# Two tiles each of experts 0 and 1 computed inside the last batch's tail

### What is the reference?

```python
x = x + xattn(layernorm(x), ctx, ctx, Wq, bq, Wk, bk, Wv, bv, We, be)
xf = layernorm(x).reshape(2048, 256)
probs = softmax(xf @ router_w + router_b)
top_w, top_idx = top_k(probs, 2)
comb = sum(top_w[..., None] * one_hot(top_idx, 8), axis=1)
for e in range(8):
    h = gelu(xf @ expert_up[e].T)                  # exact gelu
    output += comb[:, e:e+1] * (h @ expert_down[e].T)
x = x + output
```

### Which lines change?

When the first three batches are routed, the first 256 slots of experts 0 and 1 are read from the map and four indirect DMAs gather those rows. TensorE, ScalarE and VectorE compute these two times two tiles between the steps of the last batch: the weights are the stationary operand, 256 tokens are the moving one, so the up product comes out already turned, and no turn of the gelu's result is needed. GpSimd adds the four results to `out`. Of the two experts' counts, 256 (or what they have, if it is less) is taken off before the tile table is made, and the places of the later tokens start at 256; the table's columns of both experts start at slot column 2. `rows` of the last batch is filled with zeros at the start, and its store waits for the early gathers. The diff, cut to its core:

```diff
-        q_h, q_l = sb("q_h", [P, KD, L], F32R), sb("q_l", [P, KD, L], F32R)
-        kbd_h, kbd_l = sb("kbd_h", [P, KD, 8, S], F32R), sb("kbd_l", [P, KD, 8, S], F32R)
+        qk_h, qk_l = sb("qk_h", [P, 2, KD, L], F32R), sb("qk_l", [P, 2, KD, L], F32R)
+        q_h, q_l = qk_h[:, 0, :, :], qk_l[:, 0, :, :]
+        kbd_h, kbd_l = (part[:, 1, :, :].rearrange("p k (h s) -> p k h s", h=8) for part in (qk_h, qk_l))
...
+        x_early = [part.rearrange("p (t n) -> p t n", t=2) for part in
+                   (ctxT2[:, :, :, :].rearrange("p k b s -> p (k b s)")[:, 0:2 * XROW],
+                    v_all[:, :, :].rearrange("p b n -> p (b n)")[:, 0:2 * XROW])]
+        h_early = prob[:, :, :].rearrange("p i l -> p (i l)")
+        he_h, he_l = (part[:, :, :, :].rearrange("p a k l -> p (a k l)") for part in (qk_h, qk_l))
...
+            pool.wait_ge(v_se, 1)
+            pool.wait_ge(d_rows, 16 * (B - 1))
+            pool.wait_ge(d_zero, 64)
+            for e in range(2):
+                for t in range(2):
+                    g.indirect_dma_start(x_early[e][:, t, :], None, rows,
+                                         bass.IndirectOffsetOnAxis(se[:, 2 * e + t:2 * e + t + 1], 0),
+                                         bounds_check=T + P - 1).then_inc(d_early[e], 16)
             halves_rstd2(B - 1)
+
+            def add_early(e, t):
+
+                pool.wait_ge(a_ye, 2 * e + t + 1)
+                if e or t:
+                    pool.wait_ge(d_add, 32 * e + 16 * t)
+                g.indirect_dma_start(out, bass.IndirectOffsetOnAxis(se[:, 2 * e + t:2 * e + t + 1], 0),
+                                     xn[:, 2 * e + t, :], None,
+                                     bounds_check=T + P - 1, compute_op=ALU.add).then_inc(d_add, 16)
...
-            gather(0, 0, 0, col=0)
-            gather(1, 1, 0, col=1)
+            gather(0, 0, 0, col=2)
+            gather(1, 1, 0, col=3)
+            add_early(0, 0)
+            add_early(0, 1)
             pool.wait_ge(v_tab, 1)
             nt = pool.value_load(nt_i, min_val=MINT * NE, max_val=NT)
             gather(2, 0, 1)
+            add_early(1, 0)
             gather(3, 1, 1)
+            add_early(1, 1)
             add(0)
...
+            def x_high_early(e, bank):
+                act.wait_ge(p_xe, e + 1)
+                a.activation(xnT_h[:, e, :], bank, ACT.Identity).then_inc(a_xe, 1)
+
+            def gelu_early(e, b):
+                act.wait_ge(p_ue, 4 * e + b + 1)
+                o = slice(b * 512, (b + 1) * 512)
+                a.activation(he_h[:, o], bankC[:, b % 2, :], ACT.Gelu)
+                a.activation(h_early[:, o], bankC[:, b % 2, :], ACT.Gelu).then_inc(a_ge, 1)
+
+            def result_early(e):
+                act.wait_ge(p_de, e + 1)
+                for t in range(2):
+                    a.activation(xn[:, 2 * e + t, :], bankC[:, 2, t * D:(t + 1) * D], ACT.Identity,
+                                 scale=x_early[e][:, t, D + e:D + e + 1]).then_inc(a_ye, 1)
+
+            x_high_early(0, bankC[:, 2, :])
+            gelu_early(0, 0)
+            gelu_early(0, 1)
             x2_turn(B - 1)
+            gelu_early(0, 2)
+            gelu_early(0, 3)
             logit_copy(B - 1)
+            x_high_early(1, bankA[:, 0, :])
             router_exp(B - 1)
+            result_early(0)
+            for b in range(4):
+                gelu_early(1, b)
+            result_early(1)
...
+            def x_low_early(e, bank):
+                dve.wait_ge(a_xe, e + 1)
+                v.tensor_tensor(xnT_l[:, e, :], bank, xnT_h[:, e, :].bitcast(F32), ALU.subtract).then_inc(v_xe, 1)
+
+            def h_low_early(e, b):
+                dve.wait_ge(a_ge, 4 * e + b + 1)
+                o = slice(b * 512, (b + 1) * 512)
+                v.tensor_tensor(he_l[:, o], h_early[:, o], he_h[:, o].bitcast(F32), ALU.subtract).then_inc(v_he, 1)
+
+            dve.wait_ge(p_map, 8 * (B - 1) + 1)
+            v.tensor_scalar(se[:, :].rearrange("p (e c) -> p e c", e=2),
+                            bankM[:, 0:2 * COLS].rearrange("p (e c) -> p e c", e=2)[:, :, 0:2], c("spare"), None,
+                            ALU.add).then_inc(v_se, 1)
+            dve.wait_ge(p_tot, 1)
+            dve.wait_ge(v_less, 2)
+            v.tensor_scalar(less_r[:, 0:2], bankB1[0:32, 64:66], 2.0 * P, -1.0, ALU.min, ALU.mult).then_inc(v_less, 1)
+            dve.wait_ge(v_less, 3)
+            v.tensor_scalar(more_r[:, 0:2], less_r[:, 0:2].bitcast(F32), 2.0 * P, None, ALU.add).then_inc(v_less, 1)
             rden_split(B - 1)
             att(B - 1)
             att_low(B - 1)
+            x_low_early(0, bankC[:, 2, :])
             low01(B - 1)
             residual_norm2(B - 1)
+            for b in range(4):
+                h_low_early(0, b)
             logits(B - 1)
+            x_low_early(1, bankA[:, 0, :])
             router(B - 1)
             ranks(B - 1, bankB1)
...
+            for b in range(4):
+                h_low_early(1, b)
             dve.wait_ge(v_done, 1)
             v.tensor_reduce(ntile[:, :], big[:, :, :], AX_X, ALU.add).then_inc(v_done, 1)
             dve.wait_ge(v_done, 2)
...
+            v.tensor_scalar(tafter[:, :], te1[:, :], 2.5, 2.0, ALU.is_lt, ALU.mult).then_inc(v_turn, 1)
+            dve.wait_ge(v_turn, 1)
+            dve.wait_ge(v_done, 19)
+            v.tensor_tensor(pack[:, 1:2], pack[:, 1:2], tafter[:, :], ALU.add).then_inc(v_turn, 1)
...
+                    pe.wait_ge(v_less, 4)
+                    mm(everyone, one_r[0:32, :], less_r[:, :], start=False, stop=True, skip_group_check=True)
...
+                if last_batch:
+                    mm(counts[:, 0:LT * NE], one_r[0:32, :],
+                       more_r[:, :].rearrange("p (a e) -> p a e", a=1).broadcast_to([32, LT, NE]), start=False,
                        stop=False, skip_group_check=True)
...
+            def x_turn_early(e, bank):
+                pe.wait_ge(d_early[e], 32)
+                for k in range(KD):
+                    for t in range(2):
+                        o = (2 * k + t) * P
+                        last = nc.tensor.transpose(bank[:, o:o + P], x_early[e][:, t, k * P:(k + 1) * P], ident)
+                last.then_inc(p_xe, 1)
+
+            def up_early(e, b):
+                if b == 0:
+                    pe.wait_ge(v_xe, e + 1)
+                if e or b > 1:
+                    pe.wait_ge(a_ge, 4 * e + b - 1)
+                for m in (2 * b, 2 * b + 1):
+                    w = slice(m * P, (m + 1) * P)
+                    for k in range(KD):
+                        o = slice(k * 2 * P, (k + 1) * 2 * P)
+                        last = three(bankC[:, b % 2, (m % 2) * 2 * P:(m % 2 + 1) * 2 * P], up_w[:, 0, e, k, w],
+                                     up_w[:, 1, e, k, w], xnT_h[:, e, o], xnT_l[:, e, o], k == 0, k == KD - 1)
+                last.then_inc(p_ue, 1)
+
+            def down_early(e, t):
+                if e and t == 0:
+                    pe.wait_ge(a_ye, 2 * e)
+                out_ = bankC[:, 2, t * D:(t + 1) * D]
+                for m in range(KF):
+                    if t == 0 and m % 2 == 0:
+                        pe.wait_ge(v_he, 4 * e + m // 2 + 1)
+                    h = slice((2 * m + t) * P, (2 * m + t + 1) * P)
+                    mm(out_, he_h[:, h], dn_w[:, e, m, 0, :], start=(m == 0), stop=False)
+                    mm(out_, he_h[:, h], dn_w[:, e, m, 1, :], start=False, stop=False)
+                    last = mm(out_, he_l[:, h], dn_w[:, e, m, 0, :], start=False, stop=(m == KF - 1))
+                if t == 1:
+                    last.then_inc(p_de, 1)
+
             values(B - 1, range(4, 8))
             den_turn(B - 1)
             rden_turn(B - 1)
             spread(B - 1)
+            x_turn_early(0, bankC[:, 2, :])
             project_out(B - 1)
+            pe.wait_ge(v_w01, 4)
+            up_early(0, 0)
+            up_early(0, 1)
+            up_early(0, 2)
             x2_turn(B - 1)
+            up_early(0, 3)
             logits(B - 1)
+            x_turn_early(1, bankA[:, 0, :])
             logits_turn(B - 1)
+            down_early(0, 0)
+            down_early(0, 1)
             positions(B - 1, bankB1)
+            pe.wait_ge(v_w01, 8)
+            up_early(1, 0)
             pe.wait_ge(v_done, 1)
             slots(B - 1, 0)
+            up_early(1, 1)
             slots(B - 1, 1)
             mm(bankM[:, 0:P], zero_r[:, :], zero_r[:, :], start=False, stop=True, skip_group_check=True)\
                 .then_inc(p_fin, 1)
+            up_early(1, 2)
+            up_early(1, 3)
+            down_early(1, 0)
+            down_early(1, 1)
 
 
             def x_turn_f(t, ring, nth):
...
             nc.tensor.transpose(bankA[0:8, 1, 0:NTAB], pack[0:NTAB, :], ident[0:NTAB, 0:NTAB]).then_inc(p_tab, 1)
             pe.wait_ge(v_wlo, 8)
             x_turn_f(0, 0, 0)
+            pe.wait_ge(a_ge, 8)
             up_product(0, 0)
             x_turn_f(1, 1, 0)
```

(55 more changed lines are left out.)

### What does the profiler show before the change?

How to read it: one execution, slowest core, us unless ns; L and a number is a source line. 1 busy time by engine, 2 the same in 40 slices (tenths; PEclk the granted TensorE clock), 3 DMA queues, 4 the chain that set the end, 5 groups by cost and what they waited for, 6 DMA issues and landing times.

```text
span 464.5 us, 9448 instructions
## 1 busy us (share of the span) xinstructions
PE 396.3 (85%) x2154; PEld 315.9 (68%) x2155; DVE 244.7 (53%) x693; ACT 194.2 (42%) x356; POOL 166.0 (36%) x266
## 2 busy tenths in 40 slices
PE   3799897889988674499999899989898999999970
PEld 2575675666666452278888787878787888888860
DVE  3394768887789455723336437364554355333230
ACT  1265433333434312034437346556473464354430
POOL 2315022020301000224454554554546536545541
PEclk9799999998999955589999999999999999999995
DMA  8702010410401101711223627262736222222221
GB/s 277 279 2 90 1 47 0 139 45 1 137 0 54 39 0 48 244 29 24 49 34 93 168 34 215 46 204 48 211 81 173 42 36 46 34 38 42 46 34 11
DMA packets 24784, 36.49 MB, mean 79 GB/s; under 512 B 3136, under 2 KB 15872, under 8 KB 24768
## 3 DMA queue, kind: packets, MB, share of 16 engines
q1 hardware_dynamic: 17760, 26.44, 16.8%
q0 software_dynamic: 7008, 9.86, 13.4%
HBM read 27.04 MB, written 9.24 MB: 78 GB/s over the span
## 4 chain that ended last, share of the span: by engine, by line
PE 56%; issue 16%; DMA 7%; DVE 7%; POOL 5%; ACT 4%; POOLq 1%; ACTq 1%; SPq 0%; DVEq 0%
PE bankC L1385 10%; PE bankC L1106 7%; PE bankC L1108 7%; PE bankC L1107 7%; DMA xr<-rows,idx_g 5%; PE bankC L1386 5%; PE bankB L1363 5%; PE bankA L1355 2%; PE bankB L1106 2%; POOL idx_g L408 2%; PE bankA L1195 1%; PE bankM L1282 1%; POOL rstd L345 1%; PE bankB L1108 1%; PE bankB L1107 1%
## 5 line engine op out<-in xcount | busy, mean ns | idle before, releaser
L1385 PE MATMUL bankC<-dn_w,q_h 128*128 x288 | 104.7, 403 | 1.2 <-DVE q_l L1041 1.2
L1386 PE MATMUL bankC<-dn_w,q_l 128*128 x288 | 80.6, 280 | 0.0
L425 POOL DMA_INDIRECT out<-x2T,idx_s x36 | 58.0, 1612 | 21.3 <-issue 21.3
L1385 PEld LDWEIGHTS bankC<-dn_w,q_h 128*128 128x128 f32 x288 | 54.1, 188 | 12.4 <-issue 1.4
L1106 PE MATMUL bankC<-up_w,xnT_h 128*128 (+1 forms) x144 | 61.0, 424 | 0.9 <-DVE xnT_l L1035 0.9
L1048 DVE SCALAR_TENSOR_TENSOR x2T<-bankC,gate,x2T 128x256 f32<-128x256 f32 x36 | 17.4, 483 | 81.7 <-ACT x2T L614 63.2
L1108 PE MATMUL bankC<-up_w,xnT_l 128*128 (+1 forms) x144 | 57.9, 402 | 0.0
L1107 PE MATMUL bankC<-up_w,xnT_h 128*128 (+1 forms) x144 | 57.5, 399 | 0.0
L1386 PEld LDWEIGHTS bankC<-dn_w,q_l 128*128 128x128 f32 x288 | 54.2, 188 | 0.0
L609 ACT ACTIVATE raw<-bankC 128x512 f32<-128x512 f32 x72 | 43.1, 599 | 24.6 <-PE bankC L1108 24.6
L414 POOL DMA_INDIRECT xr<-rows,idx_g x38 | 42.6, 1120 | 22.3 <-issue 21.7
(11 more groups left out here) (215 smaller groups left out, 726.9 us busy)
## 6 DMA issues: line engine op xcount, KB each, us to landing
xall<-up SPq DMA_DIRECT2D x24, 256.0 KB
xall<-down SPq DMA_DIRECT2D x24, 256.0 KB
rows<-xr SPq DMA_DIRECT2D x4, 528.0 KB, 3.3
raw<-up SPq DMA_DIRECT2D x4, 512.0 KB, 4.5
raw<-down SPq DMA_DIRECT2D x4, 512.0 KB, 5.4
out<-xall SPq DMA_DIRECT2D x4, 512.0 KB, 2.8
xall<-x SPq DMA_DIRECT2D x1, 1536.0 KB, 8.5
cst<-const SPq DMA_DIRECT2D x1, 640.0 KB, 8.4
```

The source lines that it names most:

```text
L425: g.indirect_dma_start(out, bass.IndirectOffsetOnAxis(idx_s[:, 0:1], 0), y, None, bounds_check=T + P - 1, compute_op=ALU.add).then_inc(d_a ...
L1385: mm(bankC[:, 2, :], hT_h[:, o], wd, start=(m == 0), stop=False)
L1386: last = mm(bankC[:, 2, 0:D], hT_l[:, o], wd[:, 0:D], start=False, stop=(m == KF - 1))
```

### How long did it take before?

| what | value |
|---|---|
| time, median of 3 runs | 466.64 us (466.24 to 466.82) |
| the profiled execution's own time | 466.3 us |
| its span | 464.5 us |
| TensorE busy | 396.3 us (85%) |
| VectorE busy | 244.7 us (53%) |
| ScalarE busy | 194.2 us (42%) |
| GpSimd busy | 166.0 us (36%) |
| mean granted TensorE clock | 0.934 of full speed |

### Did it help?

Change in run time: -2.9%.

The changed kernel took 453.25 us, the median of five runs (451.33 to 456.9), against 466.64 us before (466.24 to 469.33). The ratio is 0.9708, with a 95% interval of 0.9664 to 0.9752. The profiled execution took 456.9 us with a span of 454.9 us, 3.6 us above its own median.

The account below looks back on a forecast made before the run. The prediction took the last batch's tail as a chain of short steps and the expert loop as bound by TensorE. It summed -26.7 + 11.5 - 2 = -17 us, less 1 or 2 for scatters: 451 us, range 443 to 460.

Parts of the forecast that it names:

- All of the 26.7 us are on the path: Expert loop: experts 0 and 1 lose two tiles each, four at 6.68 us, all counted as gain.
- The tail's 9.5 us net (11.5 less 2): Last batch's tail up to tile 0: early work adds about 11.5 us, faster up products give 2 back.
- ahead of the turn of the last batch's rows: Tail: early up products before the last batch's turn cost some 2 to 3 us.
- behind the slots: After the slots: rest of expert 1 and four subtractions of 0.68 us delay the first tile about 5 us.
- back in tile 0: Loop's first tile: its twelve up products no longer run at 0.43 us each, 2 us back.
- the gelu pairs ahead of the logit copy: ScalarE's order in the tail: paired passes of 0.60 us each before logit copy and softmax, another 3 us.
- Expert 0's down products: Tail: expected to cost little; no figure given.
- The clock: TensorE in the tail: unbroken work raises the granted clock from 0.50 by about 178 us.
- The danger that 192 products would run at the low clock: Tail: clock stays 0.50, 41 us of products go first, path grows 27 us, time near 467; chance of slower 0.04.
- One or two us for the four added scatters: GpSimd must issue them between the first gathers: another 1 or 2 us lost.

### Why the prediction came out near, with several steps wrong

The main cause of the gain is that four of 36 tiles left a loop that TensorE bounds. A tile took 6.68 us there, so 26.7 us went, and the work came back in the last batch's tail, where TensorE had been busy for half the time at the low clock, at a cost of 4.9 us: with the early tiles' work left out, and so their tokens not computed, the kernel took 447.37 us, with it 452.27 us on the same chip. The forecast was 451 us; 453.25 us were measured, then 452.27.

- **"All of the 26.7 us are on the path": wrong by 6.9 us.** From the first tile's turn (the second half of it) to the last one's the loop took 242.44 us before and 222.64 us after (203.94 to 446.38 us, and 210.14 to 432.78 in a second profiled execution of the changed kernel), which is 19.8 us less. The weights of the third expert are converted during expert 1's second tile. Before, expert 1 had four tiles, and two more hid the conversion. Now its second tile is its last, and TensorE waits 5.8 us for the third expert's weights and starts again at the low clock: 14.16 us between two turns, where the conversion cost 8.41 us before. With that one conversion a tile earlier the interval was 8.68 us and the time 448.11 us; with expert 1's four tiles left in the loop it was 8.61 us. Of the other 1.2 us, 0.5 are a gather for tile 3 that came late, and the rest is spread over the later conversions and tiles. I had counted how many tiles go, and had not asked what the tiles that go had been hiding.
- **The tail's 9.5 us net (11.5 less 2): too high by about 4 us.** By steps, the early work, left out against put in, cost 2.1 us ahead of the turn of the last batch's rows (forecast 2 to 3), 4.3 us behind the slots (forecast 5) and gave 1.9 us back in tile 0 (forecast 2). But the gelu pairs ahead of the logit copy were to cost 3 us. They took 1.96 us in the chain, and that step as a whole came out 0.4 us shorter, because the last batch's own turns and products ran at twice the rate. Expert 0's down products, forecast to cost little, cost 1.5 us. With a last 0.2 us won at the slots that makes 5.3 us by the profiles, near the 4.9 us of the measured times.
- **The clock: as forecast.** It was to be back by about 178 us; the early products fell from 0.21 to 0.12 us after 177 us. In the profile with the work left out it stayed at 0.50 up to 200 us. The danger that 192 products would run at the low clock in front of the last batch did not come about.
- **The rest of the tail, not forecast: 1.7 us.** With the early work left out the first turn was still at 205.59 us, against 203.94 before. That kernel keeps the early gathers and the cut of the counts; how its 1.7 us divide between them and the spread of single executions was not tried. In the profiles 1.3 us of it are there already at the last batch's last residual sum (175.32 against 174.00 us), and in the second profile of the changed kernel that sum starts 0.8 us earlier, at 174.55. So the first turn moved by 6.2 us in all, from 203.94 to 210.14 us, and not by the 7.0 us that 5.3 and 1.7 would make.
- **One or two us for the four added scatters: too high.** They stand ahead of the first tiles' gathers and adds in GpSimd's order, and one gather came late behind them: tile 3's turn is 0.5 us behind its time in the second profiled execution, and not at all in the first. All of TensorE's waits on gathers total 6.1 us there, against 8.5 before.

So the errors largely cancelled, and that is luck. The loop, scatters included, was to give 25.2 us (26.7 less 1.5) and gave 19.8, which is 5.4 less; the tail was to cost 9.5 us and cost 6.2, which is 3.3 less. What is left over is the 1 to 2 us by which the two measured times lie above 451.

One cost in the tail that the forecast did not list is a load of ScalarE's function table, 1.28 us just ahead of the softmax's exp, because gelu passes now stand on both sides of that exp. ScalarE's timeline in the changed kernel:

```profile
184.60 0.67 ACT L630 ACTIVATE xnT_h<-bankA 128x512 fp32r<-128x512 f32 x1
185.29 1.28 ACT L571 ACT_TABLE_LOAD   x1
186.59 0.23 ACT L571 ACTIVATE ex<-lgs 128x32 f32<-128x32 f32 x1
```

The Trainium skill, "ScalarE: Activation LUTs", section "What ACT_TABLE_LOAD costs", has 1283 ns for the load itself; the trace agrees, with 1.28 us. It did not set the end here: TensorE was in the early down products until 190.62 us, and the positions waited for them.

### What carries over to other kernels?

Work taken out of a loop takes with it what it was hiding: before a stage is shortened, look up which transfers and conversions start in it and which later step needs them, and move their start with it. Idle time of an engine in a latency chain is cheap room for independent work, in the gaps between the chain's steps more than behind its last step: here 120 products among the steps cost 3.0 us, and 72 behind the last one, which delay the next stage, 4.3 us. Work that keeps TensorE busy can pay part of its cost by the clock at which the chain's own products then run.

### What was not expected of the hardware?

How a short wait for a gather ends differs from one execution to the next. In the six profiles TensorE waited 27 times in the loop for a gather, for 1.17 to 2.19 us. After three of these waits, of 1.87, 1.89 and 2.19 us, the down products dropped from 0.23 to 0.43 us a few products later, which made intervals of 10.34, 10.36 and 10.65 us where 8.2 to 8.7 us is usual. After two others as long, of 1.94 and 2.03 us in the kernel that makes only expert 0's tiles early, they stayed at 0.23 us, with intervals of 8.87 and 9.03 us, and so they did after the 22 waits up to 1.72 us. So the length of the wait alone does not decide it, and what does was not tried. The kernel with the earlier conversion lay between 446.68 and 452.49 us in four runs. Two microseconds in one profile of such a loop are no evidence of a cause. The wait for the third expert's weights is: it is there with 5.8 to 5.9 us in all three profiles of the two kernels that leave expert 1 two tiles and convert in its second, with the early work and without, and in no other.
